# Expert loop of a mixture-of-experts layer: order of split products on TensorE, of the clip on VectorE, and of register loads

## What was changed

On TensorE, the first product runs its high-by-high and high-by-low matmuls first (three of four chunks ahead of the transposes, one behind them), and the four low-by-high matmuls last; it waits for `x_hi` at its start and for `xgT_ready`, the low part, only before those four. The second product is ordered the same way. On VectorE the order of a step was `act_low`, `take_p`, `x_low`, register load, `clip`, `gated`, and is now `act_low`, `clip`, register loads, `gated`, `x_low`, `take_p`; the splits of weights stay last. On ScalarE the register load goes from ahead of the splits to the end of the step, for the next step. The value that each iteration loaded again at its start is carried in registers.

```diff
@@ ScalarE
-            def step(t, i, par, start, before):
+            def step(t, i, par, start, before, e):
                 if start >= 1:
                     act_high(t - 1, 1 - par, first=(start < 3))
                 x_high(t + 1, 1 - par, first=(start == 0))
-                e = split_at(t)
                 for begun, part_ in ((before, 1), (e, 0)):
...
-                return e
+                return split_at(t + 1)
...
             with sc.Fori(2, pairs) as i:
-                begun = split_at(i * 2 - 1)
...
@@ TensorE
-                def first_product(chunks):
+                def first_product(lo_w, chunks):
                     for kc in chunks:
                         cols = slice(kc * P, (kc + 1) * P)
-                        mm = split_product(ps[:, 2 + par, :], xgT_hi[:, par, cols], xgT_lo[:, par, cols],
-                                           w_hi[:, :, kc, :], w_lo[:, :, kc, :], kc == 0, kc == C - 1)
+                        if lo_w:
+                            mm = pe.matmul(ps[:, 2 + par, :], xgT_lo[:, par, cols], w_hi[:, :, kc, :], start=False, stop=(kc == C - 1))
+                        else:
+                            pe.matmul(ps[:, 2 + par, :], xgT_hi[:, par, cols], w_hi[:, :, kc, :], start=(kc == 0), stop=False)
+                            mm = pe.matmul(ps[:, 2 + par, :], xgT_hi[:, par, cols], w_lo[:, :, kc, :], start=False, stop=False)
                     return mm
 
                 pe.wait_ge(w_ready, e * len(SPLIT) + len(SPLIT))
-                pe.wait_ge(xgT_ready, t + 1)
+                pe.wait_ge(x_hi, t + 1)
                 if start >= 2:
                     pe.wait_ge(guc_ready, t - 1)
-                first_product(range(C // 2))
+                first_product(False, range(C - 1))
                 after = expert_of(t + 1)
                 if start >= 1:
                     act_transposes(t - 1, 1 - par, start)
                 transpose_x(t + 1, i + par, 1 - par, first=(start == 0))
-                first_product(range(C // 2, C)).then_inc(gu_done, 1)
+                first_product(False, (C - 1,))
+                pe.wait_ge(xgT_ready, t + 1)
+                first_product(True, range(C)).then_inc(gu_done, 1)
...
-                pe.wait_ge(actT_ready, t + 1)
+                pe.wait_ge(act_hi, t + 1)
                 if start >= 3:
                     pe.wait_ge(y_ready, t - 1)
+                y = ps[:, 6 + par, :]
                 for m in range(IC):
-                    cols = slice(m * P, (m + 1) * P)
-                    mm = split_product(ps[:, 6 + par, :], actT_hi[:, par, cols], actT_lo[:, par, cols],
-                                       d_hi[:, m, :], d_lo[:, m, :], m == 0, m == IC - 1)
+                    hi = actT_hi[:, par, m * P:(m + 1) * P]
+                    pe.matmul(y, hi, d_hi[:, m, :], start=(m == 0), stop=False)
+                    pe.matmul(y, hi, d_lo[:, m, :], start=False, stop=False)
+                pe.wait_ge(actT_ready, t + 1)
+                for m in range(IC):
+                    mm = pe.matmul(y, actT_lo[:, par, m * P:(m + 1) * P], d_hi[:, m, :], start=False, stop=(m == IC - 1))
                 mm.then_inc(y_done, 1)
@@ VectorE
-            def take_p(t, par):
-                e = ve.value_load(etab[0:1, 0, bass.ds(t, 1)], min_val=0, max_val=NE - 1)
+            def expert_of(t):
+                return ve.value_load(etab[0:1, 0, bass.ds(t, 1)], min_val=0, max_val=NE - 1)
+
+            def take_p(t, par, e):
                 ve.wait_ge(xt_done, t + 1)
...
                 if start >= 1:
                     act_low(t - 1, 1 - par)
-                take_p(t + 1, 1 - par)
+                clip(t, par, first=(start < 2))
+                e, following = split_at(t), expert_of(t + 1)
+                gated(t, par)
                 x_low(t + 1, 1 - par)
-                e = split_at(t)
-                clip(t, par, first=(start < 2))
-                gated(t, par)
+                take_p(t + 1, 1 - par, following)
...
-            with ve.Fori(2, pairs) as i:
-                begun = split_at(i * 2 - 1)
-                for par in range(2):
-                    begun = step(i * 2 + par, par, 2, begun)
+            with ve.register("begun_split") as begun_reg:
+                ve.reg_mov(begun_reg, begun)
+                with ve.Fori(2, pairs) as i:
+                    begun = ve.snap(begun_reg, min_val=0, max_val=NE - 1)
+                    for par in range(2):
+                        begun = step(i * 2 + par, par, 2, begun)
+                    ve.reg_mov(begun_reg, begun)
```

More of the change, by code:

```diff
@@ L727, in step @@
                     evac_y(t - 1, i - 1 + par, (t - 1) & 3, 1 - par, first=(start < 3))
-                return e
-            begun = None
+                return split_at(t + 1)
+            begun, e = None, split_at(0)
             for t in range(4):
-                begun = step(t, t // 2, t % 2, t, begun)
-            with sc.Fori(2, pairs) as i:
-                begun = split_at(i * 2 - 1)
-                for par in range(2):
-                    begun = step(i * 2 + par, i, par, 4, begun)
+                begun, e = e, step(t, t // 2, t % 2, t, begun, e)
+            with sc.register("begun_split") as begun_reg, sc.register("split_now") as now_reg:
+                sc.reg_mov(begun_reg, begun)
+                sc.reg_mov(now_reg, e)
+                with sc.Fori(2, pairs) as i:
+                    begun, e = (sc.snap(reg, min_val=0, max_val=NE - 1) for reg in (begun_reg, now_reg))
+                    for par in range(2):
+                        begun, e = e, step(i * 2 + par, i, par, 4, begun, e)
+                    sc.reg_mov(begun_reg, begun)
+                    sc.reg_mov(now_reg, e)
             act_high(pairs * 2 - 1, 1)
@@ L1429, in _ @@
                     ve.wait_ge(tables_ready, 1)
-                    take_p(0, 0)
+                    take_p(0, 0, expert_of(0))
                     x_low(0, 0)
```

## The program it belongs to

```python
def _clamped_swiglu(x, wg, wu, wd):
    g = jnp.clip(x @ wg.T, -ALPHA, ALPHA)
    u = jnp.clip(x @ wu.T, -ALPHA, ALPHA)
    return jax.nn.silu(g) * u @ wd.T
...
_, idx = jax.lax.top_k(scores + expert_bias, K)        # E = 32, K = 4, D = 512, I = 256
topv = jnp.take_along_axis(scores, idx, axis=1)
topv = topv / (topv.sum(axis=-1, keepdims=True) + 1e-20)
probs = jnp.zeros((T, E), flat.dtype).at[jnp.arange(T)[:, None], idx].set(topv)

def body(acc, xs):
    wg, wu, wd, p = xs
    return (acc + p[:, None] * _clamped_swiglu(flat, wg, wu, wd), None)
out, _ = jax.lax.scan(body, jnp.zeros_like(flat), (gate_w, up_w, down_w, probs.T))
out = out + _clamped_swiglu(flat, shared_gate_w, shared_up_w, shared_down_w)
```

## Baseline

| what | value |
|---|---|
| time, median of 3 runs | 894.82 us (893.9 to 900.21) |
| the profiled execution's own time | 895.59 us |
| its span | 893.8 us |
| mean granted TensorE clock | 0.953 |
| TensorE matmul / VectorE / ScalarE / GpSimd busy | 86% / 64% / 43% / 33% |
| TensorE matmul instructions from 440 to 840 us | 1877, at 24 a tile |
| mean of one x_low / clip / silu / gated | 681 / 692 / 417 / 425 ns |
| mean of one split_lo / split_hi | 1758 / 1488 ns |
| DMA engines busy from 590 to 625 us | 51.8% in gathers and scatters, 39.3% in loads of weights |

### Its profile

How to read it: one execution, slowest core, us unless ns; L and a number is a source line. 1 busy time by engine, 2 the same in 40 slices (tenths; PEclk the granted TensorE clock), 3 DMA queues, 4 the chain that set the end, 5 groups by cost and what they waited for, 6 DMA issues and landing times.

```text
span 893.8 us, 15585 instructions
## 1 busy us (share of the span) xinstructions
PE 771.1 (86%) x3592; PEld 574.3 (64%) x3594; DVE 575.4 (64%) x1154; ACT 383.1 (43%) x641; POOL 298.2 (33%) x234
## 2 busy tenths in 40 slices
PE   3799999989886589988899998999999999999900
PEld 1687888868763234374677776777777777777700
DVE  3755463257776834675767776767786777767448
ACT  3432332121243341102456665666675666655300
POOL 1000000003745300001256554556555555556400
PEclk9899999999998699989999999999999999999965
DMA  9706300050112401100288899788897988876588
GB/s 342 273 1 256 98 0 1 1 212 1 48 48 85 162 24 50 45 36 25 85 190 235 228 243 303 181 217 227 227 252 173 259 237 241 226 193 115 89 260 325
DMA packets 55115, 138.88 MB, mean 155 GB/s; under 512 B 7536, under 2 KB 7664, under 8 KB 54576
## 3 DMA queue, kind: packets, MB, share of 16 engines
q1 hardware_dynamic: 37088, 94.99, 30.0%
q0 software_dynamic: 18000, 43.54, 24.6%
HBM read 99.72 MB, written 38.80 MB: 155 GB/s over the span
## 4 chain that ended last, share of the span: by engine, by line
PE 63%; DVE 13%; DMA 10%; issue 5%; ACT 3%; POOL 3%; DVEq 2%; ACTq 0%; SPq 0%; POOLq 0%
PE ps L753 14%; PE ps L755 14%; PE ps L754 14%; PE ps L768 7%; DMA work<-h_rows,stage 6%; PE ps L931 3%; PE ps L896 3%; PE ps L997 2%; PE ps L780 2%; PE ps L748 2%; DMA expert_sums<-scratch,stage 2%; DMA w_big<-in_wmod_dram 1%; DVE w_qh L1494 1%; DVE work L1359 1%; DVE xs L1495 1%
## 5 line engine op out<-in xcount | busy, mean ns | idle before, releaser
L495 POOL DMA_INDIRECT expert_sums<-scratch,stage x80 | 155.1, 1938 | 137.7 <-ACT scratch L705 127.7
L753 PE MATMUL ps<-hi_ring,xgT_hi 128*128 x320 | 133.9, 419 | 6.0 <-DVE w_big L1410 4.1
L475 POOL DMA_INDIRECT work<-h_rows,stage x81 | 81.3, 1003 | 142.4 <-DVE stage L1373 73.0
L755 PE MATMUL ps<-hi_ring,xgT_lo 128*128 x320 | 126.6, 396 | 0.0
L754 PE MATMUL ps<-w_big,xgT_hi 128*128 x320 | 125.9, 394 | 0.0
L1410 DVE TENSOR_TENSOR w_big<-w_big,hi_ring (+1 forms) x64 | 112.2, 1758 | 4.8 <-issue 4.8
L665 ACT ACTIVATE hi_ring<-w_big (+1 forms) x64 | 94.7, 1488 | 25.2 <-issue 25.2
L435 POOL TENSOR_TENSOR xs<-xs,scratch 128x512 f32<-128x512 f32 x12 | 15.7, 1312 | 198.4 <-DVEq L1262 198.4
L753 PEld LDWEIGHTS ps<-hi_ring,xgT_hi 128*128 128x128 f32 x320 | 60.7, 190 | 19.1 <-issue 8.9
L755 PEld LDWEIGHTS ps<-hi_ring,xgT_lo 128*128 128x128 f32 x320 | 60.5, 189 | 13.6
L753 PE MATMUL ps<-hi_ring,actT_hi 128*128 x160 | 64.8, 405 | 3.2 <-DVE actT_lo L1456 2.8
(11 more groups left out here) (221 smaller groups left out, 1491.3 us busy)
## 6 DMA issues: line engine op xcount, KB each, us to landing
w_big<-in_gate_dram SPq DMA_DIRECT2D x32, 512.0 KB, 5.1
w_big<-in_up_dram SPq DMA_DIRECT2D x32, 512.0 KB, 6.7
w_big<-in_down_dram SPq DMA_DIRECT2D x32, 512.0 KB, 6.0
expert_sums<-scratch SPq DMA_DIRECT2D x1, 4352.0 KB, 17.2
xs<-in_x_dram SPq DMA_DIRECT2D x4, 1024.0 KB, 10.4
h_rows<-work SPq DMA_DIRECT2D x4, 1024.0 KB, 4.2
expert_sums<-scratch SPq DMA_DIRECT2D x16, 256.0 KB, 2.0
w_qh<-expert_sums SPq DMA_DIRECT2D x8, 512.0 KB, 9.8
```

Of the source, the lines that this page charges most:

```text
L475: pool.indirect_dma_start(out=xg[:, par, :], out_offset=None, in_=h2_dram, in_offset=bass.IndirectOffsetOnAxis(ap=stage[:, par, 0:1], axis ...
L495: pool.indirect_dma_start(out=acc_dram[par], out_offset=bass.IndirectOffsetOnAxis(ap=stage[:, par, 1:2], axis=0), in_=ye[:, par, :], in_of ...
L753: pe.matmul(out, hi, w_hi, start=first, stop=False)
L755: return pe.matmul(out, lo, w_hi, start=False, stop=last)
```

## Forecast, written ahead of the run

The prediction took TensorE to set the pace in the expert loop. From 894.8 us it took 8 us for the earlier clip and added 18 us for the late gather: 905 us, range 884 to 926.

## Measured

New time over old: 1.039, so slower.

The changed kernel took 934.12 us (median of 4 runs, 923.76 to 934.88), the kernel before 895.97 us in the same comparison. The ratio is 1.039, with a 95% interval of 1.031 to 1.048: 38 us slower. The profiled execution took 934.08 us, its span is 932.3 us, and the mean granted TensorE clock is 0.946 (0.953 before).

The account below looks back on a forecast made before the run.

Parts of the forecast that it names:

- Late staging makes the gathers the limit, over a loop of two tiles.: Gather, transpose, stage, gather loop: the gather goes out 2.2 us later, rows 0.8 us late, 0.4 us a tile.
- The late gather costs 18 us: Expert loop's gathers: 30 us lost over 76 tiles, counted as 18 us because shorter landings were expected.
- A gather that no longer stands behind the scatter lands sooner: Gather on GpSimd: no longer queued right behind the previous scatter, it lands sooner; 18 us counted, not 30 us.
- under 5 us no wait is added: Strongest way to not slower: gathers clear of the scatter land in under 5 us; earlier gating gives about 886 us.
- The earlier clip wins 8 us: VectorE's clip ahead of take_p and x_low: silu, gating product and activation transposes up to 0.5 us earlier, 8 us won.

## Review

### Why the prediction got the sign right and the size wrong

The main cause: the change stages the index of the next gather at the end of VectorE's step, a median of 4.25 us behind the transposes that free the buffer in place of 1.35 us, so the gathered rows come too late and TensorE waits for them, 41.5 us in place of 4.4 us. With only take_p and its register load put back ahead of the clip the changed kernel took 884.7 us, not 934.1 us, and TensorE's waits for gathers were 4.1 us.

- "Late staging makes the gathers the limit, over a loop of two tiles." Right. Moving take_p to the end of the step in the kernel before, and nothing else, gave 965.7 us.
- "The late gather costs 18 us", that is 30 us for its lateness less 12 us for a shorter landing. This is the step that failed: putting take_p back won 49 us (934.1 with take_p last, 884.7 with it first). It is what put 934 us outside the range up to 926 us. Part of the 49 us can be the gating product, which starts 0.3 us sooner when take_p's register load goes back too.
- The forecast took the median landing of all gathers and held it against one tile. By medians its path from the staged index to the landed rows even came out, but by errors that cancel, and that is luck: it had 0.2 us to the issue and 5.9 us to the landing, less some 0.3 us for the 12 us taken off, 5.8 us in all, and the changed kernel shows 0.8 and 5.0 us. The medians together (4.25 + 0.8 + 5.0 + 0.7 us over two tiles, 5.4 us a tile) still stay below the observed 5.7 us a tile (1845 TensorE instructions from 440 to 880 us at 24 a tile). It is the late landings that make TensorE wait longest: twelve waits of over 1.5 us make 26 of the 41.5 us, and their gathers landed 5.9 to 7.0 us behind their issue, while those that TensorE did not wait for took a median of 4.8 us.
- The forecast also had no term for the clock. Seven times in the changed kernel the granted clock fell to 0.50 (1.2 GHz) about the end of such a wait of 2.0 to 2.9 us, and for the same 3592 instructions TensorE was busy 778.0 us, against 762.2 us with take_p put back. These 15.8 us, of which an estimate from the granted clocks gives 12 us to the clock, are about a third of the 49 us.
- The first of the errors: the gather was put 0.2 us behind the staged index. It starts 0.8 us behind it. In the kernel before, too, no gather started less than 0.79 us behind its index, but 36 of the 74 gathers read there from 455 to 850 us followed a scatter at once, 0.3 us behind it, and the distance was put down to that scatter. The first DMA behind a wait on GpSimd pays the 0.8 us: before, it was mostly the scatter, 0.81 us behind ScalarE's output (608.52 to 609.33); after the change it is the gather.
- The second: the duration of the gather's instruction was carried over as 0.99 us. It became 1.74 us where VectorE's low split of weights ran beside it, 54 of the 68 gathers read from 455 to 850 us, because take_p had been placed right ahead of that split. With the split cut to 32 of its 1536 columns and the rest left out, the instruction took 0.99 us again, the time fell from 934.1 to 898.1 us, and the same edit won 18.6 us in the kernel before. By this difference some 17.5 us of the loss of 38 us come from this meeting, and 21 us stay without it. Staging the index ahead of x_low, a median of 0.46 us sooner, won nothing: the instruction only grew to 2.32 us and still ended 0.86 us behind the split, and the kernel took 942.4 us.
- The row was there to be read: in the kernel before, the scatter took a median of 2.19 us beside a low split (52 of 76) and 1.59 us without one (24). A duration that has two values in one kernel says that something beside the instruction sets it.
- The Trainium skill, page "SBUF — State Buffer", section "SBUF: two separate sides", says that VectorE and GpSimd share a pair of SBUF ports, that whichever starts first gets the pair for its whole instruction while the other fully blocks, and that a VectorE operation with two inputs in SBUF takes it only against a GpSimd operation that reads SBUF. The low split has both inputs in SBUF, and the gather reads its index from there. The runs agree so far as they show the two durations and the end tied to the split's end; that it is this pair of ports was not shown by itself.
- "A gather that no longer stands behind the scatter lands sooner", and under 5 us no wait is added. The landing did fall, from a median of 5.9 us to 5.0 us with the longer instruction in it, but 0.6 us of that went to the later issue. With the short split the gathers landed a median of 4.3 us behind their issue, and TensorE still waited 18.6 us for them.
- "The earlier clip wins 8 us." About right in size: with take_p first, all that is left of the change won 10.7 us (884.72 against 895.41, ratio 0.982 to 0.994), and the waits that the 8 us were read from, those of the weight loads for the activations' transposes, fell from 22.5 to 15.4 us. Which of its parts won the 10.7 us was not separated.

### What to carry to other kernels

When a copy of a few bytes releases a DMA, its place in an engine's order is set by that DMA's deadline and not by the copy's size: follow the loop from the buffer that comes free to the data that land in it, and count the wait's own latency on the issuing engine. Before a GpSimd DMA is moved, look in the trace for its durations beside and away from long VectorE operations; two separate values are a reason not to place it next to them. A forecast of a loop by medians leaves out the late ones, and a long wait of TensorE can cost clock besides its own length. A change made of several moves is worth taking apart: here one late step hid a gain of 11 us behind a loss of 49 us.

### What the runs showed of the hardware that was not expected

- A gather that starts while VectorE's subtraction with two inputs in SBUF is running ends 0.85 or 0.86 us behind the end of that subtraction, in each of 148 gathers read from 460 to 830 us in three kernels: a median of 1.74 us in the changed kernel, 2.10 and 2.32 us in two variants, 0.98 us alone.
- The low split is not the only such operation. In the kernel with take_p put back first, seven gathers began during a gating product (two inputs in SBUF, 0.43 us); they took 1.06 to 1.23 us and ended 0.86 us behind the product's end. In three kernels 132 gathers had a clip running beside them 0.12 us after their start, and took 0.98 or 0.99 us; the clip reads PSUM.
- GpSimd starts a gather a median of 0.8 us behind the copy that stages its index, in every run; one that follows a DMA at once starts 0.3 us behind it. The kernel's own wait, an instruction of its own ahead of each DMA, is part of both.
- Two register loads on VectorE between the clip and the gating product do not fit into the wait for silu: gating starts a median of 0.33 us behind silu's end in the changed kernel (0.31 us from 667.09 to 667.40), and 0.03 us with one load in that place (642.40 to 642.43 in the run with take_p first), as in the kernel before, which has none there.
